# Graph attention with residual and LayerNorm: rows of the scaled x at a 1152-byte pitch, a side buffer dropped, and the second batch of context rows loaded later

## Chip, core, metric

The kernel runs on one core of a Trainium2 chip. The metric is the device time of one execution in microseconds (us). TensorE is PE in the profile (its weight loads PEld), VectorE is DVE, ScalarE is ACT, GpSimd is POOL, and SyncE, which here only issues DMAs, is SP.

## What is computed

```python
in_fts = context @ W_common.T                       # context 8192 x 512, W_common 256 x 512
left = in_fts @ w_left + b_left                     # one number for each node
right = in_fts @ w_right + b_right
logits = left[:, None] + right[None, :]             # 8192 x 8192
logits = where(logits >= 0, logits, 0.2 * logits)
logits = where(adj <= 0, -inf, logits)              # adj 8192 x 8192, float32, 0 or 1
coefs = softmax(logits, axis=-1)
out = layernorm(x + relu(coefs @ x), axis=-1)       # x 8192 x 256
```

## The kernel before

**The bulk.** The 8192 rows of `adj` are cut into 256 strips of 32 rows. A strip lies on 128 partitions, each quadrant of 32 partitions holding a quarter of the columns, so it is 128 x 2048 float32 (1 MB), loaded by four DMAs of 256 KB (`strip_quarter`, L209). ACT turns the 0/1 strip into a mask (`keep`, L432), DVE combines it with the table of column weights `tab` and the row's factor in `arow` (`masked`, L672), and transposes it by 32 x 32 blocks into `T` (`transposed`, L718). Each word holds two f16 numbers, a high and a low part of a weight. Four strips make a row group of 128 rows (64 groups; `g, k = divmod(n, 4)`). `T` has two halves, one for the group that PE reads and one for the next.

**PE's work** for group g waits until its four strips are transposed (`s_t`), then issues for each of 64 column blocks three matmuls with a stationary 128 x 128 and 257 moving f16 columns: high part of the weights times high part of x (L362), low times high (L363), high times low (L365). Group 0 runs the third kind in a loop of its own at the end (L373). The moving operand is a row of `X`, which for each block holds the high part of the scaled x (256 f16 and a column of factors) and, from element `XL` on, the low part. `XL = D + 8`, so the pitch of a block's row is 264 float32 words (1056 bytes), and the low part starts at byte 528.

**The start.** The context is loaded in eight 2 MB pieces into `T` and `X` (`load_context`, L237) and reduced to `right` by DVE (L523). Then x is loaded in quarters (`x_quarter`, L214), half of them on SP's queue and half on POOL's, into `xs2` (blocks 0 to 31) and one half of `T`. ACT sums squares (L396), DVE finds a scale (L601 to L617), ACT writes the high parts (L401), and DVE (L621) and POOL (L307, L311) the low parts. When these are done, `xs2` is free and holds row buffers: the output rows `y`, the rows of x for the residual (`xrow`, L230), and `lctx`.

**Left batches.** `left` is computed in 16 batches of 4 groups of rows (16 strips). A batch's context rows (1 MB, `load_left_rows`, L234) are loaded by SP, reduced by four dots on DVE (`left_dot`, L506, one at each of four strips), spread over the strips (`left_by_strip`, L511), and brought to all quadrants by a small matmul on PE (`spread_left`, L336) that stands in PE's program right behind group 1, 5, 9 and so on. Batches 0 and 1 are loaded into a buffer of their own, `gw` (8 KB in each partition), which the general branch also uses (not taken for these inputs); later batches into `lctx`, rows 8 to 15 of `xs2`. The order around the change is that in which each engine's program is written out:

```python
            sp.wait_ge(s_ld, LB)
            load_left_rows(1)
            for n in range(NS):
...
                if n == 2 * NB - 1:
                    sp.wait_ge(s_xl, JB - NPL)
                    sp.wait_ge(s_xp, NPL)
                    for h in range(2):
                        load_xrow(h)
```

`s_ld` counts left dots, `s_dot` the dots with `right`, `s_lc` landed batches (16 for each), `s_xl` and `s_xp` the low parts written by DVE and by POOL, `s_lm` the batches spread over strips. On DVE, strip n's turn is `masked(n + 1)`, `transposed(n)`, `left_step(n // 16 + 1, n % 16)`, then the finishing steps of group g - 2.

## Time and profile before

| what | us |
|---|---|
| time, median of 3 runs (lowest to highest) | 1499.91 (1498.17 to 1501.06) |
| time of the profiled execution | 1500.9 |
| its span, first to last instruction | 1499.1 |
| PE busy | 1375.4 |
| DVE busy | 1304.8 |
| ACT busy | 646.4 |
| POOL busy | 82.6 |

The span is what the profile's rows add up to; the time of the same execution is 1.8 us longer. Matmuls overlap in the records (each is shown with its full latency), so PE's pace is read from the distance between starts. A row of a timeline gives start, duration, engine, line, operation, result <- operands, and, where the engine idled before it, how long and what ended the wait.

### The profile page before, as it was taken

How to read it: one execution, taken by the hardware profiler on the slowest of the kernel's cores; microseconds unless marked ns; L12 is line 12 of the kernel's file. 1: busy time of each engine (PE TensorE's matmuls, PEld its weight loads, DVE VectorE, ACT ScalarE, POOL GpSimd, SP SyncE). 2: the span in 40 equal slices, each digit the busy share in tenths (PEclk: the TensorE clock that was granted, in tenths of full speed). 3: DMA queues.
4: the chain of work that ended last, by engine and by line, in shares of the span. 5: the costliest groups of instructions: out<-in, count | busy, mean ns of one | idle time of the engine just before them, and what ended most of it. 6: DMA issues, size and time to landing. Idle time of an engine off the chain costs nothing.

```text
span 1499.1 us, 28348 instructions
## 1 busy us (share of the span) xinstructions
PE 1375.4 (92%) x12334; PEld 1208.4 (81%) x12334; DVE 1304.8 (87%) x1156; ACT 646.4 (43%) x691; POOL 82.6 (6%) x225
## 2 busy tenths in 40 slices
PE   1007899999999999999999999999999999999998
PEld 0004788888888888888888888888888888888887
DVE  6929999898998989898998989898998999899981
ACT  0158444444544444443544444443544444444431
POOL 0201100000000000000000000000000000000000
PEclk7557999999999999999999999999999999999999
DMA  9993998989989898989889898999889898998860
GB/s 378 285 223 92 230 244 216 240 217 234 227 219 225 212 245 202 240 219 233 223 215 228 215 233 215 232 225 235 221 217 231 214 233 211 234 222 221 208 171 11
DMA packets 83471, 329.59 MB, mean 220 GB/s; under 512 B 19728, under 2 KB 40208, under 8 KB 49552
## 3 DMA queue, kind: packets, MB, share of 16 engines
q1 hardware_dynamic: 81776, 321.47, 84.6%
q0 software_dynamic: 1568, 6.29, 1.7%
q8 instruction: 96, 1.57, 0.5%
q14 instruction: 31, 0.25, 0.1%
HBM read 319.29 MB, written 8.39 MB: 219 GB/s over the span
## 4 chain that ended last, share of the span: by engine, by line
PE 88%; SPq 6%; DVE 3%; DMA 2%; ACT 1%; issue 0%; POOL 0%; POOLq 0%; ACTq 0%; DVEq 0%
PE ps L362 29%; PE ps L363 29%; PE ps L365 29%; SPq L214 4%; DMA T<-in_x_dram 1%; DVE strip L672 1%; SPq L209 1%; DVE X L621 1%; SPq L237 1%; DMA strip<-in_adj_dram 1%; DVE T L718 1%; ACT ps L396 1%; ACT X L401 0%; ACT strip L432 0%; PE pt L336 0%
## 5 line engine op out<-in xcount | busy, mean ns | idle before, releaser
L362 PE MATMUL ps<-X,T 128*128 128x257 f16 x4096 | 1125.9, 275 | 8.7 <-ACT X L401 8.7
L363 PE MATMUL ps<-X,T 128*128 128x257 f16 x4096 | 1125.5, 275 | 0.0
L365 PE MATMUL ps<-X,T 128*128 128x257 f16 x4032 | 1102.3, 273 | 0.0
L432 ACT ACTIVATE strip<-strip 128x2048 f32<-128x2048 f32 x256 | 489.3, 1911 | 502.7 <-DMA strip<-in_adj_dram 502.7
L672 DVE SCALAR_TENSOR_TENSOR strip<-tab,arow,strip 128x2048 f32<-128x2048 f32 x256 | 597.7, 2335 | 56.9 <-ACT strip L432 55.3
L718 DVE STREAM_TRANSPOSE T<-strip 128x2048 f32<-128x2048 f32 x256 | 588.6, 2301 | 59.5 <-PE ps L365 59.4
L362 PEld LDWEIGHTS ps<-X,T 128*128 128x128 f16 x4096 | 402.7, 98 | 69.5 <-ACT X L401 15.8
L363 PEld LDWEIGHTS ps<-X,T 128*128 128x128 f16 x4096 | 402.8, 98 | 50.7
L365 PEld LDWEIGHTS ps<-X,T 128*128 128x128 f16 x4032 | 394.3, 98 | 49.7
L411 ACT ACTIVATE xs<-ps,small 128x256 f32<-128x256 f32 x64 | 30.3, 473 | 140.5 <-DVE small L723 140.5
L317 POOL TENSOR_SCALAR small<-small 128x1 f32<-128x1 f32 x64 | 12.2, 190 | 1270.6 <-ACT xs L419 1270.6
L415 ACT ACTIVATE small<-small 128x1 f32<-128x1 f32 x64 | 13.0, 203 | 121.2 <-DVE xs L728 121.0
L348 PE MATMUL pt<-ident,small 128*1 128x128 f32 x1 | 0.4, 373 | 49.5 <-DVE small L601 49.5
L348 PEld LDWEIGHTS pt<-ident,small 128*1 128x1 f32 x1 | 0.1, 79 | 49.5 <-DVE small L601 49.5
L424 ACT ACTIVATE xs<-xs,small 128x256 f32<-128x256 f32 x64 | 37.5, 586 | 3.6 <-POOL small L321 3.6
L506 DVE SCALAR_TENSOR_TENSOR xs<-xs,vl 128x512 f32<-128x512 f32 x56 | 36.3, 648 | 0.0
L319 POOL TENSOR_TENSOR small<-small 128x1 f32<-128x1 f32 x64 | 35.1, 549 | 5.3
L419 ACT ACTIVATE xs<-xs,small 128x256 f32<-128x256 f32 x64 | 32.6, 509 | 2.1
L723 DVE RECIPROCAL small<-ps 128x1 f32<-128x1 f32 x64 | 8.8, 138 | 27.2 <-PE ps L365 27.2
L728 DVE SCALAR_TENSOR_TENSOR xs<-xs,small 128x256 f32<-128x256 f32 x64 | 29.5, 461 | 1.1 <-ACT xs L411 1.1
L523 DVE SCALAR_TENSOR_TENSOR tab<-T,ps 128x512 f32<-128x512 f32 x32 | 20.9, 727 | 7.8 <-DMA T<-in_L_gnn_context_dram 7.8
L336 PE MATMUL pt<-L,R 128*128 128x16 f32 x32 | 5.1, 234 | 23.5 <-DVE L L511 23.5
(93 smaller groups left out, 222.8 us busy)
## 6 DMA issues: line engine op xcount, KB each, us to landing
strip<-in_adj_dram SPq DMA_DIRECT2D x1016, 256.0 KB, 4.7
xs<-in_L_gnn_context_dram SPq DMA_DIRECT2D x14, 1024.0 KB, 9.8
T<-in_L_gnn_context_dram SPq DMA_DIRECT2D x4, 2048.0 KB, 17.6
X<-in_L_gnn_context_dram SPq DMA_DIRECT2D x4, 2048.0 KB, 34.1
xs<-in_x_dram SPq DMA_DIRECT2D x64, 128.0 KB, 5.2
out_dram<-xs SPq DMA_DIRECT2D x64, 128.0 KB, 5.0
gw<-in_L_gnn_context_dram SPq DMA_DIRECT2D x2, 1024.0 KB, 17.4
xs<-in_x_dram SPq DMA_DIRECT2D x4, 512.0 KB, 48.3
```

Source lines behind the costliest of these rows:

```text
L214: queue.dma_start(xrows(j0, j1 - j0)[q * B:(q + 1) * B, :, :], x[q * NQ + j0 * B:q * NQ + j1 * B, :].rearrange("(j p) d -> p j d", p=B)).t ...
L319: nc.gpsimd.tensor_tensor(st(5, o), st(4, o), power, ALU.pow).then_inc(s_rstd, 1)
L362: nc.tensor.matmul(ps[o][:, 0:D + 1], hi, X16[:, jb, 0:D + 1], start=(i == 0), stop=False)
L363: nc.tensor.matmul(ps[o][:, 0:D + 1], lo, X16[:, jb, 0:D + 1], start=False, stop=False)
L365: m = nc.tensor.matmul(ps[o][:, 0:D + 1], hi, X16[:, jb, XL:XL + D + 1], start=False, stop=(i == JB - 1))
L411: nc.scalar.activation(y[:, o, :], ps[o % 2][:, 0:D], ACT.Relu, scale=st(0, o)).then_inc(s_y, 1)
L419: nc.scalar.activation(junk_row, y[:, o, :], ACT.Square, bias=st(2, o), accum_out=st(3, o)).then_inc(s_var, 1)
L424: nc.scalar.activation(y[:, o, :], y[:, o, :], ACT.Identity, scale=st(5, o), bias=st(6, o)).then_inc(s_out, 1)
L432: nc.scalar.activation(s, s, ACT.Relu, scale=KEEP).then_inc(s_m, 1)
L506: nc.vector.scalar_tensor_tensor(out=junk, in0=rows[:, q, :], scalar=1.0, in1=vl[:, :], op0=ALU.mult, op1=ALU.mult, accum_out=l4[:, q:q + ...
L672: nc.vector.scalar_tensor_tensor(out=s, in0=tab[:, :], scalar=arow[:, n:n + 1], in1=s, op0=ALU.max, op1=ALU.min).then_inc(s_p, 1)
L718: nc.vector.transpose(T[:, o, :, k * B:(k + 1) * B], strip[:, b, :].rearrange("p (j i) -> p j i", i=B)).then_inc(s_t, 1)
```

## The change

The pitch of a row of `X` becomes 288 words (1152 bytes) and the low part starts at byte 576. `gw` is no longer a buffer of its own: the general branch takes it from rows 20 to 27 of `xs2`, and the left batches 0 and 1 go to `lctx` like all others. Since the x quarters overwrite `lctx`, SP and POOL load x only after the four dots of batch 0 (`s_ld`) in place of the 16th right dot (`s_dot`). Batch 1 is loaded behind strip 11, after the low parts are written. The four dots of a batch stand at strips 8 to 11 of 16, before at 7 to 10.

```diff
--- before.py
+++ after.py
@@ -34,7 +34,7 @@
     NS = N // B
     SG = P // B
     NG = N // P
-    XL = D + 8
+    XL = D + 32
     XW = XL
     NB = 4
     NY = 4
@@ -72,7 +72,6 @@
         T = sb("T", [P, 2, JB, P])
         xs2 = sb("xs2", [P, HB, D])
         strip = sb("strip", [P, NB, NQ])
-        gw = sb("gw", [P, NQ])
         arow = sb("arow", [P, NS])
         ident = sb("ident", [P, P])
         ones = sb("ones", [B, P])
@@ -92,7 +91,6 @@
         y = xs2[:, 0:NY, :]
         xrow = xs2[:, NY:NY + 2, :]
         junk_row = xs2[:, NY + 2, :]
-        lctx01 = gw[:, :].rearrange("p (g k) -> p g k", k=CIN)
         lctx = xs2[:, 8:16, :].rearrange("p j d -> p (j d)").rearrange("p (g k) -> p g k", k=CIN)
         ljunk = xs2[:, 16:20, :].rearrange("p j d -> p (j d)").rearrange("p (b k) -> p b k", k=CIN)
 
@@ -140,7 +138,8 @@
         pt = stack.enter_context(nc.psum_tensor("pt", [P, 512], F32))
         vl = stack.enter_context(nc.psum_tensor("vl", [P, CIN], F32))
         tab = stack.enter_context(nc.psum_tensor("tab", [P, NQ], F32))
-        gw16 = gw[:, :].bitcast(F16)
+        gw = xs2[:, 20:28, :].rearrange("p j d -> p (j d)")
+        gw16 = gw.bitcast(F16)
 
         s_id = sem("identity_ready")
         s_one = sem("ones_ready")
@@ -231,7 +230,7 @@
 
             def load_left_rows(b):
                 rows = ctx_in[b * LB * P:(b + 1) * LB * P, :].rearrange("(g p) k -> p g k", p=P)
-                sp.dma_start(lctx01 if b < 2 else lctx, rows).then_inc(s_lc, 16)
+                sp.dma_start(lctx, rows).then_inc(s_lc, 16)
 
             def load_context(c):
                 sp.dma_start(cstage[c], ctx_in.rearrange("(p j) k -> p j k", p=P)[:, c * CT:(c + 1) * CT, :]).then_inc(
@@ -251,12 +250,10 @@
             for n in range(NB):
                 for q in (0, 1):
                     strip_quarter(sp, n, q)
-            sp.wait_ge(s_dot, 2 * CT)
+            sp.wait_ge(s_ld, LB)
             for c in range(NX):
                 for q in (0, 1):
                     x_quarter(sp, c, q, s_x[c])
-            sp.wait_ge(s_ld, LB)
-            load_left_rows(1)
             for n in range(NS):
                 g, k = divmod(n, SG)
                 if n + NB < NS:
@@ -265,6 +262,7 @@
                 if n == 2 * NB - 1:
                     sp.wait_ge(s_xl, JB - NPL)
                     sp.wait_ge(s_xp, NPL)
+                    load_left_rows(1)
                     for h in range(2):
                         load_xrow(h)
                 if n % LW == 12 and n // LW + 2 < NLB:
@@ -294,7 +292,7 @@
             for n in range(NB):
                 for q in (2, 3):
                     strip_quarter(nc.gpsimd, n, q, s_adjp[n])
-            pool.wait_ge(s_dot, 2 * CT)
+            pool.wait_ge(s_ld, LB)
             for c in range(NX):
                 for q in (2, 3):
                     x_quarter(nc.gpsimd, c, q, s_xq[c])
@@ -434,7 +432,7 @@
             def exponentials(n, b):
                 s = strip[:, b, :]
                 act.wait_ge(s_z, n + 1)
-                nc.scalar.activation(gw[:, :], s, ACT.Exp, bias=nb2, scale=-SLOPE * BIG).then_inc(s_wrel, 1)
+                nc.scalar.activation(gw, s, ACT.Exp, bias=nb2, scale=-SLOPE * BIG).then_inc(s_wrel, 1)
                 nc.scalar.activation(s, s, ACT.Exp, bias=nb1, scale=-BIG).then_inc(s_m, 1)
 
             def general_steps(it):
@@ -528,7 +526,7 @@
                     dve.wait_ge(s_v, 2)
                     dve.wait_ge(s_lc, 16)
                     for q in range(LB):
-                        left_dot(0, q, lctx01, tab[:, q * CIN:(q + 1) * CIN])
+                        left_dot(0, q, lctx, tab[:, q * CIN:(q + 1) * CIN])
                     dve.wait_ge(s_const, 3)
                     left_by_strip(0)
             rmax, nrmin = amx[:, 0:1], amx[:, 1:2]
@@ -588,14 +586,6 @@
                 nc.vector.scalar_tensor_tensor(out=X16[:, :, XL + D], in0=F[:, :], scalar=FSCALE, in1=X16[:, :, D],
                                                op0=ALU.mult, op1=ALU.subtract).then_inc(s_one_col, 1)
 
-            def second_left_dots():
-                dve.wait_ge(s_lc, 32)
-                for q in range(LB):
-                    left_dot(1, q, lctx01, Xflat[:, q % 2 * CIN:(q % 2 + 1) * CIN])
-                    if q < LB - 1:
-                        dve.wait_ge(s_ld, LB + q)
-                left_by_strip(1)
-
             def x_factors():
                 dve.wait_ge(s_ss, JB // SW)
                 nc.vector.tensor_reduce(ssx, SS[:, :], AX.X, ALU.max).then_inc(s_sc, 1)
@@ -631,14 +621,12 @@
                 dve.wait_ge(s_tab, 3)
 
             def left_step(b, k, fast=True):
-                if not fast and isinstance(b, int) and b == 1 and k <= 11:
-                    return
-                if 7 <= k < 7 + LB:
-                    q = k - 7
+                if 8 <= k < 8 + LB:
+                    q = k - 8
                     if q == 0:
                         dve.wait_ge(s_lc, (b + 1) * 16)
                     dve.wait_ge(s_ld, b * LB + q - 1)
-                    left_dot(b, q, lctx01 if isinstance(b, int) and b == 1 else lctx, ljunk[:, q % 2, :])
+                    left_dot(b, q, lctx, ljunk[:, q % 2, :])
                 if k == 11:
                     left_by_strip(b)
                 if k == 13:
@@ -703,7 +691,7 @@
                                                op1=ALU.add).then_inc(s_z, 1)
                 dve.wait_ge(s_m, n + 1)
                 dve.wait_ge(s_wrel, n + 1)
-                chain(nc.vector.tensor_tensor(s, s, gw[:, :], ALU.max))
+                chain(nc.vector.tensor_tensor(s, s, gw, ALU.max))
                 chain(nc.vector.tensor_scalar(hi, s, PSCALE, None, ALU.mult))
                 chain(nc.vector.scalar_tensor_tensor(out=s, in0=s, scalar=PSCALE, in1=hi, op0=ALU.mult,
                                                      op1=ALU.subtract))
@@ -770,7 +758,6 @@
                     if g >= 2:
                         finish(g - 2, (g - 2) % NY, g // 2, k)
             with dve.Else():
-                second_left_dots()
                 general_tables()
                 one_columns()
                 x_factors()
```

The rows of the order below name engine line, operation, result <- operands with the shape, the semaphores waited for, and a count. The first place is SP's DMA program, from strip 10 to strip 13. Before:

```order
L209 DMA strip<-in_adj_dram 32x2048 [waits words_transposed]
L209 DMA strip<-in_adj_dram 32x2048 x3
L209 DMA strip<-in_adj_dram 32x2048 [waits words_transposed]
L209 DMA strip<-in_adj_dram 32x2048 x3
L230 DMA xs<-in_x_dram 128x256 [waits x_low_ready_by_pool,x_low_ready]
L230 DMA xs<-in_x_dram 128x256
L209 DMA strip<-in_adj_dram 32x2048 [waits words_transposed]
L209 DMA strip<-in_adj_dram 32x2048 x3
L209 DMA strip<-in_adj_dram 32x2048 [waits words_transposed]
```

Now (the lines are those of the changed file, one less):

```order
L208 DMA strip<-in_adj_dram 32x2048 [waits words_transposed]
L208 DMA strip<-in_adj_dram 32x2048 x3
L208 DMA strip<-in_adj_dram 32x2048 [waits words_transposed]
L208 DMA strip<-in_adj_dram 32x2048 x3
L233 DMA xs<-in_L_gnn_context_dram 128x4x512 [waits x_low_ready_by_pool,x_low_ready]
L229 DMA xs<-in_x_dram 128x256 x2
L208 DMA strip<-in_adj_dram 32x2048 [waits words_transposed]
L208 DMA strip<-in_adj_dram 32x2048 x3
```

The load of batch 1 now stands behind strip 11 and ahead of the two rows of x; ahead of strip 4, where it stood before, there is none. The second place is DVE's program at strips 7 to 9 (L672 masks, L718 transposes, L506 is a left dot), before:

```order
L672 SCALAR_TENSOR_TENSOR strip<-tab,arow,strip 128x2048 [waits mask_or_exponentials_ready]
L506 SCALAR_TENSOR_TENSOR xs,small<-gw,vl 128x512 [waits left_dots_done,group_context_in]
L672 SCALAR_TENSOR_TENSOR strip<-tab,arow,strip 128x2048 [waits mask_or_exponentials_ready]
L718 STREAM_TRANSPOSE T<-strip 128x64x32 [waits words_masked,products_done]
L506 SCALAR_TENSOR_TENSOR xs,small<-gw,vl 128x512 [waits left_dots_done]
L723 RECIPROCAL small<-ps 128x1 [waits products_done]
L672 SCALAR_TENSOR_TENSOR strip<-tab,arow,strip 128x2048 [waits mask_or_exponentials_ready]
L718 STREAM_TRANSPOSE T<-strip 128x64x32 [waits words_masked]
L506 SCALAR_TENSOR_TENSOR xs,small<-gw,vl 128x512 [waits left_dots_done]
L728 SCALAR_TENSOR_TENSOR xs,small<-xs,small 128x256 [waits xrow_in0,quotient_ready]
```

Now (L660, L706 and L504 in the changed file):

```order
L660 SCALAR_TENSOR_TENSOR strip<-tab,arow,strip 128x2048 [waits mask_or_exponentials_ready] x2
L706 STREAM_TRANSPOSE T<-strip 128x64x32 [waits words_masked,products_done]
L504 SCALAR_TENSOR_TENSOR xs,small<-xs,vl 128x512 [waits left_dots_done,group_context_in]
L711 RECIPROCAL small<-ps 128x1 [waits products_done]
L660 SCALAR_TENSOR_TENSOR strip<-tab,arow,strip 128x2048 [waits mask_or_exponentials_ready]
L706 STREAM_TRANSPOSE T<-strip 128x64x32 [waits words_masked]
L504 SCALAR_TENSOR_TENSOR xs,small<-xs,vl 128x512 [waits left_dots_done]
L716 SCALAR_TENSOR_TENSOR xs,small<-xs,small 128x256 [waits xrow_in0,quotient_ready]
```

The first dot of batch 1, with its wait for the landing, has moved from ahead of the mask of strip 9 to behind the transpose of strip 8. The third is DVE at strips 10 and 11, before:

```order
L672 SCALAR_TENSOR_TENSOR strip<-tab,arow,strip 128x2048 [waits mask_or_exponentials_ready]
L718 STREAM_TRANSPOSE T<-strip 128x64x32 [waits words_masked]
L506 SCALAR_TENSOR_TENSOR xs,small<-gw,vl 128x512 [waits left_dots_done]
L672 SCALAR_TENSOR_TENSOR strip<-tab,arow,strip 128x2048 [waits mask_or_exponentials_ready]
L718 STREAM_TRANSPOSE T<-strip 128x64x32 [waits words_masked]
L511 TENSOR_TENSOR L<-small 128x16 [waits left_dots_done]
```

Now:

```order
L660 SCALAR_TENSOR_TENSOR strip<-tab,arow,strip 128x2048 [waits mask_or_exponentials_ready]
L706 STREAM_TRANSPOSE T<-strip 128x64x32 [waits words_masked]
L504 SCALAR_TENSOR_TENSOR xs,small<-xs,vl 128x512 [waits left_dots_done]
L660 SCALAR_TENSOR_TENSOR strip<-tab,arow,strip 128x2048 [waits mask_or_exponentials_ready]
L706 STREAM_TRANSPOSE T<-strip 128x64x32 [waits words_masked]
L504 SCALAR_TENSOR_TENSOR xs,small<-xs,vl 128x512 [waits left_dots_done]
L509 TENSOR_TENSOR L<-small 128x16 [waits left_dots_done]
```

A fourth dot (the last L504) now stands between the transpose of strip 11 and L509, which PE waits for.

## Rows read from the trace of the kernel before

**Rows 1.** The page: its head, and shares of the chain by engine.
```profile
span 1499.1 us, 28348 instructions
...
PE 88%; SPq 6%; DVE 3%; DMA 2%; ACT 1%; issue 0%; POOL 0%; POOLq 0%; ACTq 0%; DVEq 0%
```

**Rows 2.** Timeline of PE near 800 us: start, duration, what ran.
```profile
799.79 0.27 PE L362 MATMUL ps<-X,T 128*128 128x257 f16 x1
...
800.01 0.27 PE L365 MATMUL ps<-X,T 128*128 128x257 f16 x1
...
801.44 0.27 PE L362 MATMUL ps<-X,T 128*128 128x257 f16 x1
```

**Rows 3.** The chain of waits: start, duration, engine, tile and line.
```profile
30.86 1.18 SPq L214
32.09 16.54 SPq L214
...
84.95 16.46 DMA T<-in_x_dram
...
1492.82 0.12 PE ps L365
```

**Rows 4.** Timeline of DVE, 28 to 200 us.
```profile
32.34 0.14 DVE L506 DVE_READ_ACCUMULATOR tab<-gw,vl 128x1 f32 x1
...
162.71 2.30 DVE L718 STREAM_TRANSPOSE T<-strip 128x2048 f32<-128x2048 f32 x1
164.94 0.65 DVE L506 SCALAR_TENSOR_TENSOR xs<-gw,vl 128x512 f32<-128x512 f32 x1
...
165.93 2.35 DVE L672 SCALAR_TENSOR_TENSOR strip<-tab,arow,strip 128x2048 f32<-128x2048 f32 x1 [0.24 <-ACT strip L432]
...
178.74 2.30 DVE L718 STREAM_TRANSPOSE T<-strip 128x2048 f32<-128x2048 f32 x1
180.96 0.13 DVE L511 TENSOR_TENSOR L<-small 128x16 f32<-128x16 f32 x1
```

**Rows 5.** Timeline of ACT, 60 to 200 us.
```profile
118.75 1.90 ACT L432 ACTIVATE strip<-strip 128x2048 f32<-128x2048 f32 x1
...
168.25 1.92 ACT L432 ACTIVATE strip<-strip 128x2048 f32<-128x2048 f32 x1 [2.00 <-DMA strip<-in_adj_dram]
...
193.40 1.91 ACT L432 ACTIVATE strip<-strip 128x2048 f32<-128x2048 f32 x1 [1.66 <-DMA strip<-in_adj_dram]
```

**Rows 6.** Timeline of SP's DMA issues, 85 to 200 us.
```profile
94.73 1.02 SPq L234 DMA_DIRECT2D gw<-in_L_gnn_context_dram  x1
...
155.91 0.82 SPq L230 DMA_DIRECT2D xs<-in_x_dram  x2
...
187.36 0.43 SPq L234 DMA_DIRECT2D xs<-in_L_gnn_context_dram  x1
```

**Rows 7.** DMA issues from 94, 155.9 and 187 us: times to landing.
```profile
gw<-in_L_gnn_context_dram SPq DMA_DIRECT2D x1, 1024.0 KB, 18.3
...
xs<-in_x_dram SPq DMA_DIRECT2D x1, 128.0 KB, 12.9
...
xs<-in_L_gnn_context_dram SPq DMA_DIRECT2D x1, 1024.0 KB, 10.0
```

**Rows 8.** Timeline of PE between row groups 1 and 2.
```profile
179.00 0.27 PE L365 MATMUL ps<-X,T 128*128 128x257 f16 x1
181.15 0.40 PE L336 MATMUL pt<-L,R 128*128 128x16 f32 x2 [1.88 <-DVE L L511]
181.39 0.27 PE L362 MATMUL ps<-X,T 128*128 128x257 f16 x1
```

**Rows 9.** Timeline of PE at row group 0's start.
```profile
114.20 0.38 PE L362 MATMUL ps<-X,T 128*128 128x257 f16 x1 [1.61 <-ACT X L401]
...
118.84 0.27 PE L362 MATMUL ps<-X,T 128*128 128x257 f16 x1
```

**Rows 10.** Busy by engine, 114.2 to 118.6 us; then PEclk, DMA share, GB/s.
```profile
114.20:118.60 4.40, 4.40 (x21) 2.89 (x22) 4.40 (x12) 4.40 (x12) 0.00 (x0) 0.50 1.03 242
```


## The prediction

> **What bounds the kernel now.** I read the page first, then PE's timeline in the middle of the run, then the chain of waits for the start, and last the timelines of DVE, ACT, SP and PE from 150 to 200 us. The page gives the span, 1499.1 us, and puts 88% of the chain on PE [rows 1]. In the middle of the run PE starts a matmul every 0.110 us: 15 of them from 799.79 to 801.44 [rows 2]. From its first matmul of group 2 at 181.39 [rows 8] to the start of its last at 1492.82 [rows 3] there are 62 groups of 192 matmuls, 11904 in all; at 0.110 us they take 1309.4 us, and 1311.4 us are there, the 14 left-spread steps in between included. So **after 181.39 PE never waits, and the end is set by two things only: when group 2 starts, and PE's pace.** Whatever delays group 2 delays the end by as much; whatever shortens the pace counts 12,224 times.
>
> The time before group 2 is set by others. Up to about 101 us it is the DMA stream (x lands at 84.95 + 16.46 = 101.41) [rows 3]. Then the scaling of x runs through ACT and DVE, and the last stretch is DVE masking and transposing strips 8 to 11: DVE's left-spread input L511 ends it at 180.96, and PE, idle since about 179.3, follows at 181.15 [rows 4, 8].
>
> **Edit 1: pitch 1152, low part at byte 576.** A pace changes only if PE reads some rows slower than others for where they start. Block j's high part starts at 1056 j, which lies at 0 (even j) or 32 (odd j) within 64 bytes, the low part at 16 or 48; afterwards all are at 0. The trace has both kinds in a row, and L362 (high) and L365 (low) follow at the same 0.11 us steps [rows 2]. So rows that already start at a 64-byte boundary are no faster than the others, and I take 0. Bounds: nothing on one side; on the other the pace of 257 columns at 2.4 GHz, the level of a granted clock of 1.00, is 107.1 ns, so at most 2.9 ns x 12,224 = 35 us of gain. The trace lies at the 0 end, with alike steps for unlike starts.
>
> The Trainium skill (SBUF — State Buffer, Specifications (TRN2)) has 16-byte cachelines and a penalty for each crossing into a new line; all old and new starts are multiples of 16 and a 514-byte row touches 33 lines either way, so by it too the edit gives nothing. Its page TensorE: Matmul & The Clock Gate (Wait — 56ns, not 53.3ns?) gives about 2.5 ns over N / 2.4 GHz, 109.6 ns here; the rows show 110, and were the new rows to reach the page's figure, the sum would be 5 us lower.
>
> **Edit 2: x loads wait for batch 0's dots.** SP reaches the first x quarter at 30.86 [rows 3]. The last dot of batch 0 ends with its accumulator at 32.34 + 0.14 = 32.48 [rows 4], 1.6 us later. But SP's very next issue is stuck for 16.54 us behind a full queue [rows 3], so the transfers have a backlog that a delay of 1.6 us does not empty. I take 0; if it were not hidden, 1.6 us. POOL's x loads come far later than 32 us and are not touched.
>
> **Edit 3: batch 1 no longer ahead of strip 4.** The load was issued at 94.73 [rows 6] and landed 18.3 us later at 113.0 [rows 7]. Strips 4 to 7 now land some 3 to 4 us sooner, and nobody needs it: ACT masks strip 4 at 118.75, without waiting, after its first 13 high parts [rows 5]. Gain 0. x itself stands ahead of that load in the queue, so 0 there too.
>
> **Edit 4: batch 1 behind strip 11, first dot behind the transpose of strip 8.** This is the term that matters.
> - When it is issued: SP passed the same waits for the low parts at 155.91, where it issued the two x rows [rows 6]. The batch goes out then.
> - When it lands: the first x row took 12.9 us, to 168.8 [rows 7], although it is only 128 KB. It stood behind strips 8 to 11; ACT gets strip 11 at 168.25 [rows 5]. So the batch starts to move at about 168.2. What 1 MB adds behind a strip is seen once: batch 2, issued at 187.36, landed 10.0 us later at 197.4 [rows 6, 7], and ACT had got the strip ahead of it at 193.40 [rows 5]. That is 4.0 us, so **batch 1 lands at 172.2**. Lower bound: batch 2's 10.0 us from issue with no regard to the backlog, 165.9. Upper bound: 172.7, a strip's own 1 MB at 4.5 us (242 GB/s [rows 10]).
> - Who waits: DVE. The transpose of strip 8 begins at 162.71 and hands over to the next step at 164.94 [rows 4]; the dot that follows must now wait to 172.2. Queued behind it on DVE are the masks of strips 10, 11 and 12 and the transposes of 9, 10 and 11, and by these the loads of strips 13 to 15.
> - What comes after: from 164.94 to PE's first matmul of group 2, 181.39, the old program takes 16.45 us, with a wait of 0.24 for a strip that disappears, and three left dots. The new one has four dots, the last between the transpose of strip 11 and L511: + 0.65 [rows 4]. So group 2 starts 16.45 - 0.24 + 0.65 = 16.9 us after the landing, at 189.1. **Delay 7.7 us** (bounds 182.8 and 189.6: 1.4 and 8.2 us). Strip 12, behind the batch and the x rows, should be masked by about 180, and DVE wants it at about 184, so it is no second wait.
>
> **Edit 5: what the gap does to PE's clock.** PE now has nothing to do from 179.3 to 189. After the last long gap it started group 0 at 114.20 with a granted clock of 0.50, the 1.2 GHz level [rows 10], and the steps became short at 118.84 [rows 9]: 22 matmuls in 4.64 us, where 0.110 each would be 2.42. **Price 2.2 us.** Before, the gap ahead of group 2 was only 1.88 us and the clock stayed at the full level [rows 8]. Bounds: 0 if the clock does not fall, 4.4 if the slow stretch lasts twice as long.
>
> **Edit 6: dots at strips 8 to 11 in all later batches.** In the steady run DVE does, from the transpose of strip 8 to L511, four transposes (2.2), three masks (2.3), four dots (0.65) and about 0.6 of finishing steps: 19 us. PE needs 192 x 0.110 = 21.1 us for the group before. The extra 0.65 us fits, so 0; if DVE were late each time it would be 14 x 0.65 = 9 us at most. After group 2 DVE has ample time for group 3, since PE's own start is late by as much.
>
> **Sum.** 0 + 0 + 0 + 7.7 + 2.2 + 0 = 9.9 us. The profiled execution took 1500.9 us and would take 1510.8, with a span of 1509.0. Its time stood 1.0 us over the median, so the median goes from 1499.91 to **1509.8**, + 0.66%. A difference of 0.2%, 3 us, is about what a measurement of this kernel can tell.
>
> **Rivals.**
> 1. **PE's pace gains from the 64-byte starts.** For it: PE's steps are 2.9 ns longer than 257 columns need, and it is the bound for 1311 us; against it: even and odd blocks, high and low parts all step alike [rows 2]. It decides from 9.9 / 12,224 = 0.8 ns in each matmul; at half of the 2.9 ns it gives - 18 + 10, about 1492. This is the case on the other side, chance 0.06.
> 2. **The batch overtakes the backlog** and lands at 165.9, as batch 2's 10.0 us would have it. DVE waits 1 us, the gap on PE stays near 3.5 us and the clock holds: about + 1.4, 1501.5. Against it is the x row's 12.9 us for 128 KB in the very same place [rows 7]. Chance 0.08.
> 3. **The batch lands soon behind strip 11**, near 169 like the x row: + 4.5, and with the clock + 4.5 to 6.7, so 1504.4 to 1506.6. Chance 0.15.
> 4. **More is exposed**: the x loads' 1.6 us, a longer slow stretch of the clock, or a strip that comes late: up to 8.2 + 4.4 + 1.6 = 14.2, 1514.1. Chance 0.13.
>
> **How the numbers follow.** The forecast has 0.58, the four rivals the rest. The range 1504 to 1514 holds the forecast, rival 3 and nearly all of rival 4. Faster by over 0.2%: rival 1, 0.06. Within 0.2%: rival 2, 0.08. Slower: 0.86.
>
> **What the profile would show.** PE's steps at 0.110 us; the batch issued at about 155.9; DVE idle behind the transpose of strip 8 for about 7 us, released by that landing; L511 near 188.7 and group 2 near 189; a granted clock of 0.50 for the first 4 to 5 us of group 2; x landing near 101.4 as before; and PE without a wait afterwards. The prediction is wrong if the steps change, if the batch lands well before 170, or if PE starts to wait for L511 in later batches.

## The result and the profile after

The changed kernel takes 1508.31 us (median of 6 runs, 1505.93 to 1510.39); the kernel before, in the same comparison, takes 1499.33 us (6 runs, 1498.1 to 1501.06). The ratio is 1.0059, 95% interval 1.0047 to 1.0071: **9.0 us slower**. 1509.8 us was forecast.

| | before | after |
|---|---|---|
| profiled execution, us | 1500.9 | 1508.67 |
| its span | 1499.1 | 1506.8 |
| PE busy | 1375.4 | 1376.3 |
| DVE busy | 1304.8 | 1306.0 |
| PE: start of group 0 | 114.20 | 113.29 |
| PE: start of group 2 | 181.39 | 187.04 |
| PE: start of the last matmul | 1492.66 | 1500.43 |

The page of the changed kernel: its head, PE's busy time, the shares of the chain, and the group of the left-spread step.

```profile
span 1506.8 us, 28348 instructions
...
PE 1376.3 (91%) x12334; PEld 1206.6 (80%) x12334; DVE 1306.0 (87%) x1156; ACT 645.9 (43%) x691; POOL 83.0 (6%) x225
...
PE 87%; SPq 4%; DMA 3%; ACT 3%; DVE 2%; POOL 1%; issue 0%; POOLq 0%; ACTq 0%; DVEq 0%
...
L334 PE MATMUL pt<-L,R 128*128 128x16 f32 x32 | 5.3, 241 | 30.8 <-DVE L L509 30.8
```

PE's busy time is the same within 1 us, so nothing was added to its work. The last row has something new: PE idled 30.8 us ahead of this small matmul, of which some 21 us are the very first one's wait, as before. The timeline of DVE of the changed kernel, 150 to 205 us, answers to [rows 4]:

```profile
161.56 2.30 DVE L706 STREAM_TRANSPOSE T<-strip 128x2048 f32<-128x2048 f32 x1
169.96 0.69 DVE L504 SCALAR_TENSOR_TENSOR xs<-xs,vl 128x512 f32<-128x512 f32 x1 [6.10 <-DMA xs<-in_L_gnn_context_dram]
...
185.67 0.65 DVE L504 SCALAR_TENSOR_TENSOR xs<-xs,vl 128x512 f32<-128x512 f32 x1
...
186.37 0.17 DVE L509 TENSOR_TENSOR L<-small 128x16 f32<-128x16 f32 x1
```

Behind the transpose of strip 8 (L706 at 161.56) DVE is idle for 6.10 us until the batch lands. Then come the masks and transposes that were queued behind, and only at 185.67 the fourth dot and at 186.37 L509, which PE waits for. SP's issues, and from the chain of waits the landings of x and of the batch (compare [rows 6, 3]):

```profile
155.01 0.39 SPq L233 DMA_DIRECT2D xs<-in_L_gnn_context_dram  x1
155.45 0.98 SPq L229 DMA_DIRECT2D xs<-in_x_dram  x2
163.88 18.81 SPq L208 DMA_DIRECT2D strip<-in_adj_dram  x12
```

```profile
84.50 16.00 DMA T<-in_x_dram
...
155.01 14.92 DMA xs<-in_L_gnn_context_dram
```

The batch was issued at 155.01 and took 14.92 us for its 1 MB. ACT shows what held the strips back:

```profile
161.67 1.91 ACT L430 ACTIVATE strip<-strip 128x2048 f32<-128x2048 f32 x1 [2.42 <-DMA strip<-in_adj_dram]
170.77 0.47 ACT L409 ACTIVATE xs<-ps,small 128x256 f32<-128x256 f32 x1 [7.19 <-DVE small L711]
171.14 1.90 ACT L430 ACTIVATE strip<-strip 128x2048 f32<-128x2048 f32 x1
...
176.97 1.89 ACT L430 ACTIVATE strip<-strip 128x2048 f32<-128x2048 f32 x1
```

Strip 10 was masked at 161.67. Strip 11 (L430 at 171.14), which had landed at 167.1, had to wait behind L409, which waited 7.19 us for DVE's reciprocal, the instruction behind the stalled dot; a DVE stall stops ACT as well. Strip 12 is masked at 176.97 without a wait, in time for DVE at 181.18. PE in the gap, and the windows of group 2's start (PEclk is the third column from the end), to set beside [rows 8, 10]:

```profile
186.60 0.60 PE L334 MATMUL pt<-L,R 128*128 128x16 f32 x2 [9.89 <-DVE L L509]
187.04 0.38 PE L360 MATMUL ps<-X,T 128*128 128x257 f16 x1
...
191.30 0.34 PE L363 MATMUL ps<-X,T 128*128 128x257 f16 x1
191.47 0.27 PE L360 MATMUL ps<-X,T 128*128 128x257 f16 x1
```

```profile
188.00:190.00 2.00, 2.00 (x11) 1.36 (x10) 2.00 (x2) 1.33 (x1) 0.00 (x0) 0.50 1.07 258
192.00:194.00 2.00, 2.00 (x20) 1.78 (x19) 2.00 (x2) 1.89 (x1) 0.00 (x0) 1.00 1.06 279
```

PE idled 9.89 us, and the granted clock fell to 0.50 at 181.2, in the midst of this idle time. The first 21 matmuls of group 2, 187.04 to 191.47, ran 0.21 us apart at a granted clock of 0.50, the 1.2 GHz level, then 0.11 apart. Later, the pace is the old one:

```profile
799.75 0.27 PE L361 MATMUL ps<-X,T 128*128 128x257 f16 x1
...
801.40 0.27 PE L361 MATMUL ps<-X,T 128*128 128x257 f16 x1
```

There are 15 steps in 1.65 us, 0.110 us each, as in [rows 2], though all rows of `X` now start at a multiple of 64 bytes.

### The profile page after: what moved, and what is told of

It reads as the page before. It is cut to its first block, busy times and chain, and to the rows that moved or that the text cites. A ratio compares the mean times of both kernels' runs of the same rounds, so it can differ in the third digit from the quotient of the medians.

```text
span 1506.8 us, 28348 instructions
## 1 busy us (share of the span) xinstructions
PE 1376.3 (91%) x12334; PEld 1206.6 (80%) x12334; DVE 1306.0 (87%) x1156; ACT 645.9 (43%) x691; POOL 83.0 (6%) x225
## 4 chain that ended last, share of the span: by engine, by line
PE 87%; SPq 4%; DMA 3%; ACT 3%; DVE 2%; POOL 1%; issue 0%; POOLq 0%; ACTq 0%; DVEq 0%
PE ps L360 29%; PE ps L361 29%; PE ps L363 29%; SPq L213 3%; ACT X L399 1%; DMA T<-in_L_gnn_context_dram 1%; DMA T<-in_x_dram 1%; DMA xs<-in_L_gnn_context_dram 1%; ACT ps L394 1%; ACT strip L430 0%; DVE T L706 0%; POOL X L309 0%; POOL xs L305 0%; DVE tab L521 0%; DVE strip L660 0%
## 5 line engine op out<-in xcount | busy, mean ns | idle before, releaser
L360 PE MATMUL ps<-X,T 128*128 128x257 f16 x4096 | 1121.7, 274 | 9.0 <-ACT X L399 8.8
L361 PE MATMUL ps<-X,T 128*128 128x257 f16 x4096 | 1121.0, 274 | 0.0
L363 PE MATMUL ps<-X,T 128*128 128x257 f16 x4032 | 1101.7, 273 | 0.0
L430 ACT ACTIVATE strip<-strip 128x2048 f32<-128x2048 f32 x256 | 489.0, 1910 | 488.8 <-DMA strip<-in_adj_dram 488.3
L706 DVE STREAM_TRANSPOSE T<-strip 128x2048 f32<-128x2048 f32 x256 | 588.8, 2301 | 66.3 <-PE ps L363 65.2
L660 DVE SCALAR_TENSOR_TENSOR strip<-tab,arow,strip 128x2048 f32<-128x2048 f32 x256 | 597.3, 2334 | 51.6 <-ACT strip L430 50.1
L360 PEld LDWEIGHTS ps<-X,T 128*128 128x128 f16 x4096 | 402.7, 98 | 73.5 <-ACT X L399 21.9
L361 PEld LDWEIGHTS ps<-X,T 128*128 128x128 f16 x4096 | 401.9, 98 | 49.6
L363 PEld LDWEIGHTS ps<-X,T 128*128 128x128 f16 x4032 | 394.9, 98 | 49.4
L409 ACT ACTIVATE xs<-ps,small 128x256 f32<-128x256 f32 x64 | 30.3, 474 | 156.3 <-DVE small L711 156.3
L315 POOL TENSOR_SCALAR small<-small 128x1 f32<-128x1 f32 x64 | 12.3, 192 | 1278.9 <-ACT xs L417 1278.9
L504 DVE SCALAR_TENSOR_TENSOR xs<-xs,vl 128x512 f32<-128x512 f32 x60 | 39.0, 650 | 6.1 <-DMA xs<-in_L_gnn_context_dram 6.1
L334 PE MATMUL pt<-L,R 128*128 128x16 f32 x32 | 5.3, 241 | 30.8 <-DVE L L509 30.8
L334 PEld LDWEIGHTS pt<-L,R 128*128 128x128 f32 x32 | 5.2, 206 | 32.1 <-issue 21.7
```

The lines of the kernel that those rows point to most:

```text
L360: nc.tensor.matmul(ps[o][:, 0:D + 1], hi, X16[:, jb, 0:D + 1], start=(i == 0), stop=False)
L361: nc.tensor.matmul(ps[o][:, 0:D + 1], lo, X16[:, jb, 0:D + 1], start=False, stop=False)
L363: m = nc.tensor.matmul(ps[o][:, 0:D + 1], hi, X16[:, jb, XL:XL + D + 1], start=False, stop=(i == JB - 1))
L409: nc.scalar.activation(y[:, o, :], ps[o % 2][:, 0:D], ACT.Relu, scale=st(0, o)).then_inc(s_y, 1)
L430: nc.scalar.activation(s, s, ACT.Relu, scale=KEEP).then_inc(s_m, 1)
L504: nc.vector.scalar_tensor_tensor(out=junk, in0=rows[:, q, :], scalar=1.0, in1=vl[:, :], op0=ALU.mult, op1=ALU.mult, accum_out=l4[:, q:q + ...
```

## The experiments

The time before group 0 lies between 110.2 and 115.8 us over the profiled executions, one of each kernel, and follows the DMA stream of the first 100 us: in the kernel before, the changed kernel and x_wait_only alike, group 0 begins 12.79 us behind the landing of x. So beside the ratio I read from PE's timeline of each profiled execution two stretches that this does not touch: from group 0's first matmul to group 2's, and from there to the start of the last matmul. All the comparisons are with the kernel before.

| kernel | ratio (95% interval) | group 0 to 2, us | group 2 to last, us |
|---|---|---|---|
| before | | 67.19 | 1311.27 |
| the change | 1.0059 (1.0047 to 1.0071) | 73.76 | 1313.39 |
| pitch_back | 1.0054 (1.0041 to 1.0067) | 73.94 | 1312.60 |
| late_load_only | 1.0054 (1.0039 to 1.0070) | 73.62 | 1313.68 |
| late_load_dots7 | 1.0071 (1.0054 to 1.0087) | 78.38 | 1313.36 |
| dots_only | 1.0011 (1.0002 to 1.0020) | 68.31 | 1312.94 |
| x_wait_only | 0.9990 (0.9975 to 1.0005) | 67.23 | 1311.27 |
| early_batch | 1.0008 (0.9999 to 1.0016) | 67.86 | 1312.93 |
| filled_gap | 1.0042 (1.0026 to 1.0059) | 74.58 | 1312.93 |
| filled_gap_long | 1.0040 (1.0026 to 1.0054) | 75.57 | 1311.27 |
| odd_pitch | 1.0073 (1.0058 to 1.0087) | 73.28 | 1317.41 |
| pitch_1064 | 1.0059 (1.0042 to 1.0075) | 74.39 | 1313.86 |
| early_dots | 0.9988 (0.9976 to 1.0001) | 65.67 | 1311.28 |
| early_dots_1056 | 0.9992 (0.9978 to 1.0006) | 66.16 | 1311.28 |

The stretches come from one execution of each kernel, so they show an edit's path but not its spread. The theory is that the whole loss comes from the late batch, in two terms: DVE's wait, which delays group 2, and the slow clock behind PE's gap. The rivals are a gain of the 64-byte starts hidden below a larger loss, and shares of the other edits.

### pitch_back and late_load_only: which edit

On the changed kernel:

```diff
-    XL = D + 32
+    XL = D + 8
```

> The changed kernel with the old pitch of 1056 bytes and the low part at byte 528 again; everything else of the change stays. My theory (the loss is the late batch and PE's gap, the starts of X's rows are worth nothing): as the changed kernel, ratio to the kernel before 1.005 to 1.007, PE's steps 110.0 ns, DVE idle 5 to 7 us behind the transpose of strip 8. Rival (the 64-byte starts gain something that the late batch hides): slower than the changed kernel, by 0.8 ns x 12224 = 10 us if they gained as much as the batch costs.

Measured: 1508.58 us, ratio 1.0054, and a mean step of 109.90 ns between matmuls from 230 to 1480 us, the very number of the changed kernel and of the kernel before (the 14 short left-spread steps are in this mean). The pitch is worth nothing in either direction. From group 2 to the last matmul this kernel takes 1312.60 us, less than the changed kernel's 1313.39, because the clock was back at 1.00 at 187.9, 2.8 us behind its start of group 2, and not 4.4 us.

On the kernel before, the load of batch 1 and the dots alone:

```diff
-            sp.wait_ge(s_ld, LB)
-            load_left_rows(1)
...
                     sp.wait_ge(s_xp, NPL)
+                    load_left_rows(1)
...
-                if 7 <= k < 7 + LB:
-                    q = k - 7
+                if 8 <= k < 8 + LB:
+                    q = k - 8
```

> The kernel before with only two edits: batch 1 (into the side buffer) loaded behind strip 11, and the dots at strips 8 to 11. Pitch, side buffer and the waits of the x loads as before. My theory: the full loss, ratio 1.005 to 1.007, DVE idle some 6 us behind the transpose of strip 8, group 2 at 187 to 189 with the granted clock at 0.50. Rival: less than two thirds of the loss, the rest from the buffers or the x loads' wait.

Measured: 1508.14 us, ratio 1.0054. From its timelines of DVE and PE:

```profile
168.38 0.69 DVE L505 SCALAR_TENSOR_TENSOR xs<-gw,vl 128x512 f32<-128x512 f32 x1 [5.91 <-DMA gw<-in_L_gnn_context_dram]
```

```profile
185.02 0.61 PE L335 MATMUL pt<-L,R 128*128 128x16 f32 x2 [9.77 <-DVE L L510]
```

A wait of 5.91 us on DVE for a batch that lands in `gw`, and 9.77 us of idle PE: the same two rows as in the changed kernel, with the side buffer and the pitch of before. The landing counts, not the place that it lands in.

### late_load_dots7: what stands behind the wait

As late_load_only, with the dots left at strips 7 to 10:

```diff
-            sp.wait_ge(s_ld, LB)
-            load_left_rows(1)
...
                     sp.wait_ge(s_xp, NPL)
+                    load_left_rows(1)
```

> The kernel before with only the load of batch 1 moved behind strip 11; the dots stay at strips 7 to 10, so the first one waits ahead of the mask of strip 9. My theory (DVE's in-order queue behind the wait is what costs): the landing stays near 170, and now the mask of strip 9 and the transpose of strip 8 (4.5 us) wait behind it too, less the fourth dot: group 2 at about 187 + 4.5 - 0.65 = 191, ratio about 1.008 to 1.010. Rival (only the landing matters, whatever stands behind it): as the changed kernel, 1.006.

Measured: 1510.7 us, ratio 1.0071, 78.38 us from group 0 to group 2.

```profile
168.07 0.69 DVE L505 SCALAR_TENSOR_TENSOR xs<-gw,vl 128x512 f32<-128x512 f32 x1 [12.61 <-DMA gw<-in_L_gnn_context_dram]
```

```profile
189.04 0.61 PE L335 MATMUL pt<-L,R 128*128 128x16 f32 x2 [12.86 <-DVE L L510]
```

The batch lands at about the same time (168.07 against 168.38), but the wait is now 12.61 us long, since it begins ahead of the mask of strip 9. Group 2 comes 78.38 - 73.62 = 4.8 us later than in late_load_only. The expected 4.5 - 0.65 = 3.9 was for the mask and the transpose less a dot; the landing, counted from group 0, is 0.4 us later in this execution. So the work in order behind the wait is paid in full, and the move of the dots to strip 8 made the loss smaller than it would have been. This rests on the traces: the ratio is below the 1.008 to 1.010 that was expected, and its interval also holds the rival's 1.006.

### dots_only and x_wait_only: the small edits

On the kernel before, the `left_step` lines of the diff above alone:

> The kernel before with only the dots moved from strips 7 to 10 to strips 8 to 11. My theory: group 2 starts 0.65 us later (182.0) and nothing else moves; in the other 14 batches DVE's slack takes the dot: ratio 1.000 to 1.001. Rival (each batch pays): 14 x 0.65 = 9 us, 1.006.

Measured: 1501.02 us, ratio 1.0011 (1.0002 to 1.0020). Later batches pay nothing: PE's waits for L511 are its first and this one.

```profile
179.74 0.40 PE L336 MATMUL pt<-L,R 128*128 128x16 f32 x2 [2.97 <-DVE L L511]
```

```profile
180.00:183.00 3.00, 3.00 (x20) 2.27 (x20) 3.00 (x2) 1.91 (x1) 0.00 (x0) 0.63 0.99 255
183.00:186.00 3.00, 3.00 (x24) 2.42 (x23) 3.00 (x3) 0.90 (x2) 0.00 (x0) 0.80 0.63 153
186.00:189.00 3.00, 3.00 (x29) 2.67 (x28) 2.96 (x5) 1.49 (x1) 0.00 (x0) 1.00 1.05 249
```

PE idled 2.97 us here, against 1.88 in [rows 8], and from 180.8 the granted clock was 0.50 for about 3 us, which the kernel before did not have. Group 2 came 68.31 - 67.19 = 1.1 us later and the rest took 1.7 us longer, 1312.94 against 1311.27. The expected 0.65 us left out that one more microsecond of idle PE may cost a stretch of slow clock.

On the kernel before, in SP's program and in POOL's:

```diff
-            sp.wait_ge(s_dot, 2 * CT)
+            sp.wait_ge(s_ld, LB)
...
-            pool.wait_ge(s_dot, 2 * CT)
+            pool.wait_ge(s_ld, LB)
```

> The kernel before with only the x loads' wait changed from the 16th right dot to batch 0's dots. My theory: SP issues the first x quarter at 32.4 instead of 30.9, the backlog hides it, x lands at 101 to 102, ratio 0.999 to 1.001. Rival (the delay passes through): + 1.6 us, 1.001, and x lands 1.6 us later.

Measured: 1498.59 us, ratio 0.9990 (0.9975 to 1.0005). SP's issues and the chain's landing of x:

```profile
32.30 42.92 SPq L214 DMA_DIRECT2D xs<-in_x_dram  x4
75.26 17.56 SPq L214 DMA_DIRECT2D T<-in_x_dram  x6
```

```profile
81.91 17.41 DMA T<-in_x_dram
```

SP began 1.4 us later than in [rows 3], at 32.30, and x landed at 99.3, in one execution, which is not later than the 101.4 of before. One landing proves little, as the start varies by more than that; it is the ratio that tells, since a delay of 1.6 us would be 1.0011, above the interval. The delay does not pass through.

### filled_gap and filled_gap_long: the clock's share

On the changed kernel, in PE's program ahead of the left-spread step (with 186 in place of 160 in filled_gap_long); the products are not used:

```diff
+                if g == 1:
+                    idle16 = ident[:, :].bitcast(F16)[:, 0:P]
+                    for _ in range(160):
+                        nc.tensor.matmul(pt[:, 3 * P:4 * P], idle16, idle16, start=True, stop=True)
                 if g % LB == 1 and g // LB + 1 < NLB:
```

> The changed kernel with 160 extra small matmuls (128 columns of the identity, into an unused part of a PSUM bank, about 9 us) between group 1 and the left-spread step, so that PE is busy in the gap. My theory of two terms: the clock stays at 1.00 at group 2's start and the slow 21 matmuls go: 2.1 us less than the changed kernel, group 2 still at about 187. Rival (the clock's part is an artefact, all of the loss is the wait): same as the changed kernel.

Measured: 1507.31 us, ratio 1.0042. This one told little: PE still idled ahead of the left-spread step, and the clock fell just behind it.

```profile
187.90 0.40 PE L334 MATMUL pt<-L,R 128*128 128x16 f32 x2 [1.99 <-DVE L L513]
```

```profile
186.00:188.00 2.00, 0.10 (x1) 0.11 (x1) 1.97 (x5) 0.00 (x0) 0.00 (x0) 1.00 0.84 195
188.00:190.00 2.00, 2.00 (x15) 1.59 (x16) 2.00 (x1) 1.43 (x1) 0.00 (x0) 0.73 1.07 285
190.00:192.00 2.00, 2.00 (x11) 1.42 (x10) 2.00 (x2) 0.49 (x1) 0.00 (x0) 0.50 0.98 234
```

> As filled_gap with 186 extra small matmuls instead of 160, about 10.4 us: the first try left 2.2 us idle ahead of group 2 and the clock fell behind it all the same. My theory: with under 1 us idle the granted clock stays at 1.00 through group 2, and from group 2's first to the last matmul it takes 1311.3 us as before the change, not 1313.4; the start of group 2 stays where the late batch puts it (73 to 75 us after group 0). Rival: the clock falls anyway, 1313.

Measured: 1505.31 us, ratio 1.0040. Windows over the start of group 2, which is at 185.73:

```profile
184.00:186.00 2.00, 2.00 (x36) 1.98 (x34) 1.97 (x4) 0.26 (x1) 0.00 (x0) 1.00 0.97 235
186.00:188.00 2.00, 2.00 (x21) 1.78 (x19) 2.00 (x2) 1.66 (x1) 0.00 (x0) 1.00 1.06 246
```

The clock stays at 1.00, and group 2 to the end takes 1311.27 us, to the hundredth what the kernel before takes, against 1313.39. That is the second term, 2.12 us. The start of group 2 is 1.8 us later than in the changed kernel (75.57 against 73.76 from group 0 to 2): 0.8 us since the batch landed later behind group 0, and 1.0 us since the fill ran too long (its input L513 was written at 184.2, and the left-spread step began at 185.53 without a wait). By these two stretches the kernel would gain only 0.3 us on the changed one. Its ratio is lower by 0.0019, some 3 us, but the two intervals overlap, so the medians do not show the second term; the clock and the second stretch do.

### early_batch and early_dots: the loss taken back

On the changed kernel. The batch is loaded as soon as the rows that it overwrites are free, when the DMA engines idle (a DMA share of 0.00 from 134 to 140 us in the changed kernel):

```diff
-        lctx = xs2[:, 8:16, :]...
-        ljunk = xs2[:, 16:20, :]...
+        lctx = xs2[:, 24:32, :]...
+        ljunk = xs2[:, 20:24, :]...
-        gw = xs2[:, 20:28, :]...
+        gw = xs2[:, 12:20, :]...
...
+                if n == NB - 1:
+                    sp.wait_ge(s_xl, 40)
+                    load_left_rows(1)
                 if n == 2 * NB - 1:
                     sp.wait_ge(s_xl, JB - NPL)
                     sp.wait_ge(s_xp, NPL)
-                    load_left_rows(1)
```

> The changed kernel with batch 1 loaded between strips 7 and 8, as soon as 40 low parts are written (about 138 us, when the DMA engines are idle), into rows 24 to 31 of the x buffer instead of 8 to 15; pitch 1152, no side buffer, dots at strips 8 to 11 stay. My theory: DVE's 6 us wait at strip 8 and PE's slow start of group 2 go, only the fourth dot behind strip 11 (0.65 us) is left: 1500 to 1501 us, ratio 1.000 to 1.001, group 2 at about 182. Rival (other edits take part of the 9 us): still 3 us or more over the kernel before.

Measured: 1501.83 us, ratio 1.0008. SP's issue, its time to landing, and PE's wait:

```profile
139.84 0.39 SPq L233 DMA_DIRECT2D xs<-in_L_gnn_context_dram  x1
```

```profile
xs<-in_L_gnn_context_dram SPq DMA_DIRECT2D x1, 1024.0 KB, 5.4
```

```profile
183.40 0.40 PE L336 MATMUL pt<-L,R 128*128 128x16 f32 x2 [2.52 <-DVE L L511]
```

With no strips ahead of it the same 1 MB lands in 5.4 us and not 14.9, and from group 0 to 2 there are 67.86 us, 0.67 over the kernel before: the fourth dot. The rest took 1312.93 us: behind the gap of 2.52 us the clock again was at 0.50 for a stretch, as in dots_only. With this load moved, and other rows as its target, the ratio falls from 1.0059 to 1.0008.

early_dots also takes the dots out of the path:

```diff
                     if n == 2 * SG - 1:
+                        batch_one(0, 2)
                         masked(n + 1)
+                        batch_one(2, LB)
+                        left_by_strip(1)
```

`batch_one(a, b)` issues dots a to b - 1 of batch 1 with their waits, and `left_step` leaves them out.

> The changed kernel with batch 1 loaded as in early_batch, and its four dots and their spread put ahead of and behind the mask of strip 8, where DVE waits for strips 8 and 9 (2.0 and 1.4 us before the change). Theory: all four fit into these waits, L511's place no longer holds PE, group 2 starts at 180 to 181, about 1 us ahead of the kernel before, ratio 0.999 to 1.000. Rival (the dots push the masks of strips 8 and 9 and with them all strips): as early_batch or up to 1 us slower.

Measured: 1498.55 us, ratio 0.9988 (0.9976 to 1.0001), 65.67 us from group 0 to 2. DVE's dots and the masks of strips 8 and 9:

```profile
152.54 0.65 DVE L506 SCALAR_TENSOR_TENSOR xs<-xs,vl 128x512 f32<-128x512 f32 x1
...
154.56 2.35 DVE L671 SCALAR_TENSOR_TENSOR strip<-tab,arow,strip 128x2048 f32<-128x2048 f32 x1 [0.74 <-ACT strip L432]
156.82 0.68 DVE L506 SCALAR_TENSOR_TENSOR xs<-xs,vl 128x512 f32<-128x512 f32 x1
...
158.90 2.35 DVE L671 SCALAR_TENSOR_TENSOR strip<-tab,arow,strip 128x2048 f32<-128x2048 f32 x1 [0.57 <-ACT strip L432]
```

```profile
178.45 0.28 PE L362 MATMUL ps<-X,T 128*128 128x257 f16 x1 [0.46 <-DVE T L717]
```

The masks still wait for their strips (0.74 and 0.57 us), so the dots fit into time that was idle. PE's wait for group 2 is 0.46 us, for the last transpose and no more for L511. That is 1.5 us less than in the kernel before in this stretch of the trace. In the medians 1.4 us is not separated from no difference.

### odd_pitch, pitch_1064, early_dots_1056: do starts matter at all

On the changed kernel (pitch 1060 bytes; pitch_1064 has `D + 10`, and early_dots_1056 is early_dots with `D + 8`):

```diff
-    XL = D + 32
+    XL = D + 9
```

> The changed kernel with a pitch of 1060 bytes and the low part at byte 530, so that hardly any row starts at a multiple of 16 bytes. My theory (PE's pace does not depend on the starts): as the changed kernel within 0.2%, steps of 110.0 ns. Rival (starts matter, and both kernels only lie on the good side): PE's steps grow, by 1 ns for each 12 us of the total.

> The changed kernel with a pitch of 1064 bytes and the low part at byte 532: all rows start at multiples of 4 bytes, half of the high parts at 8 and all low parts at 4 or 12 within 16. It tells what odd_pitch's slower pace (mean step 110.19 ns against 109.90, 3.2 us in the median) hangs on. Theory A (starts off a multiple of 4 bytes): steps 110.0 ns, as the changed kernel. Theory B (starts off a multiple of 16 bytes): a mean step some 0.2 to 0.3 ns longer, 2 to 4 us over the changed kernel, and 1315 to 1317 us from group 2 to the end.

> early_dots with the old pitch of 1056 bytes. Theory (64-byte starts are worth nothing over 16-byte ones, and early_dots is the best version by the early batch alone): as early_dots, ratio 0.998 to 1.000 to the kernel before, 65.7 us from group 0 to group 2 and 1311.3 from there to the end. Rival: slower than early_dots by 1 us or more from group 2 on.

Measured: odd_pitch 1511.71 us, ratio 1.0073; pitch_1064 1508.0, 1.0059; early_dots_1056 1497.57, 0.9992, with the two stretches of early_dots within 0.5 us, as expected. The chain has one left-spread step for each four groups, so two of them are a clock for PE's pace. First the kernel before (L336), then the changed kernel, odd_pitch and pitch_1064:

```profile
350.65 0.13 PE pt L336 x2
...
1366.08 0.13 PE pt L336 x2
```

```profile
358.43 0.13 PE pt L334 x2
...
1373.85 0.13 PE pt L334 x2
```

```profile
360.13 0.13 PE pt L334 x2
...
1378.21 0.13 PE pt L334 x2
```

```profile
359.06 0.13 PE pt L334 x2
...
1375.14 0.13 PE pt L334 x2
```

The 12 batches in between, 9216 large matmuls, take 1015.43 us before the change and 1015.42 in the changed kernel. With pitch 1060 they take 1018.08, with 1064 1016.08: 0.29 and 0.07 ns for each matmul more. So the starts do matter a little, though the intervals of odd_pitch's ratio and the changed kernel's overlap, and only the traces show it clear of noise: the rival had a point that the old and the new pitch could not show, as both lie on the flat side. Neither of my two theories for pitch_1064 holds as put; it is close to A, with 0.9 us over the run.

Which starts cost is not settled, and it is not simply those off a multiple of 4 bytes. In odd_pitch only the low parts, which L363 reads, have such starts, and the steps from L361 to L363 and from L363 to L360 were 109.4 and 109.6 ns. The slow step, 111.9 ns in the mean, is from L360 to L361, which both read the high part. Sorted by where that part starts within 16 bytes (0, 4, 8, 12), it is 110.1, 111.6, 112.5 and 113.3 ns. In pitch_1064 the slow step is another, from L363 to the next L360, 110.9 ns against 110.0 and 109.4. I leave the rule open. The old starts, 0, 16, 32 and 48 within 64 bytes, and the new ones, all 0, give one and the same pace.

The Trainium skill (SBUF — State Buffer, Specifications (TRN2)) counts crossings of 16-byte lines. In odd_pitch a 514-byte row touches 33 lines from every one of its starts, as in the changed kernel, yet its pace is 0.29 ns longer; by that rule alone it would not be.

## Why the prediction was right

- **What bounds the kernel.** PE never waits behind group 2's start, before or after; the loss is how much later group 2 starts, and how it starts. This held in all the runs above. Two numbers of the working are a little off, without weight: the last matmul starts at 1492.66 in the timeline and not at 1492.82, where the chain has it, and the trace has 12,288 large matmuls, 11,904 of them from group 2 on, and not 12,224.
- **Edit 1, pitch: 0.** Measured 0: pitch_back, and 1015.42 against 1015.43 us for 12 batches. The argument from the mixed starts of before was enough here, but it was luckier than it looked, since odd_pitch shows that other starts can cost.
- **Edits 2 and 3: 0.** x_wait_only shows the later start of x's loads without a loss. The batch's early place was worth nothing to the strips: SP's last quarter of strip 7 landed 6.1 us sooner, counted from the landing of x, where the forecast had 3 to 4 us, and ACT masks strip 4 without a wait in both kernels.
- **Edit 4: 7.7 us, measured 6.6** (73.76 - 67.19). The tail behind the landing was 16.9 us by my sum and 187.04 - 169.96 = 17.1 in the trace, so its order and durations were right. The term that was a little off is the landing: 16.3 us after the issue (155.91 to 172.2), measured 14.92. The trace tells which part of it. The issues of the changed kernel in the window 154.41 to 154.45, which holds the last quarter of strip 11 alone, issued at 154.44:

```profile
strip<-in_adj_dram SPq DMA_DIRECT2D x1, 256.0 KB, 12.6
```

It landed at 167.1, 12.1 us behind the batch's issue, where the forecast had 12.3. The batch landed 2.9 us behind it, where I had added the 4.0 us of batch 2. In all eight kernels with the late batch this distance is between 2.4 and 3.2 us. A likely reason, not tested: a strip quarter issued at 190.12, behind batch 2, landed at 196.7, ahead of batch 2's 197.3, so the two shared the engines, while the quarter issued behind batch 1, at 163.88, landed at 171.5, after it. The upper bound's 4.5 us for a strip's 1 MB was also not what 242 GB/s gives, 4.3 us. Rival 2, a landing at 165.9, did not happen; its premise that the clock holds at a gap of 3.5 us hardly stands either, since a slow stretch came behind 2.52 us in early_batch. Rival 3, with 4.5 us of delay, was 2.1 us off, the forecast 1.1.
- **Edit 5, clock: 2.2 us, measured 2.12.** 21 slow matmuls against 22 predicted; filled_gap_long removes just this term. That it came out within 0.1 us is in part luck: in the late-batch kernels at a pitch of 1056 or 1152 bytes and with an empty gap, the rest behind group 2's start is 1.3 to 2.4 us over 1311.27 (pitch_back, late_load_only), depending on when the clock came back.
- **Edit 6, later batches: 0.** PE waits for the left-spread step once at the start and once more at most, at group 2, in all these kernels; no later batch makes it wait. What I missed is that the fourth dot alone may bring a slow clock at group 2 (dots_only, 1.7 us); in the changed kernel it is contained in edit 5.
- **The sum**, 6.6 + 2.1 = 8.7 us in the trace, is the 9.0 us of the medians within the spread of the runs; 9.9 was forecast, 1.1 of it too much for the landing. The difference of the two profiled executions, 7.8 us, has in it that the second reached group 0 0.9 us earlier.

## What to carry to other kernels

A load that is moved has to be costed at its new place in the queue, by what another transfer at that very place took from issue to landing, and then by everything that stands in order behind the instruction that waits for it. Look for a stretch where the DMA engines idle and for the first moment at which the target is free: here a load issued 15 us sooner landed in 5.4 us, and PE's start of group 2 was late only by the moved dot. Before paying for an alignment, look whether rows of the old layout already have the start that is wanted, and whether they run any faster.

## What was not expected of the hardware

- The clock of PE reacted to gaps of 2 to 3 us. With 1.88 and 1.91 us of idle ahead of the left-spread step it stayed at 1.00 (the kernel before, x_wait_only); with 2.52 and 2.97 us it was at 0.50 for about 3 us soon after, at a cost of 1.7 us. It also fell behind 1.99 us of idle in filled_gap, where small matmuls had run before, so the length of the idle time alone does not tell.
- The layout of the moving f16 rows set the pace a little. At a pitch of 1060 bytes (high parts at every multiple of 4, low parts 2 bytes off) a matmul of 257 columns took 0.29 ns more in the mean, 3.4 us over 11904 of them; at 1064 bytes (high parts at multiples of 8, low parts 4 bytes off) it took 0.07 ns more. Starts at multiples of 16 and of 64 bytes did not differ. Pitch and both starts changed together, so no single start has a price here.
